# Pieces stored as often as the products need them: three stores a side, four loads of 48 rows a chunk

## What was changed

The DRAM tensor `piece_dram` gets six places of 8 rows a side where it had three, one for each product. A side is stored by three transfers of two pieces each (high and mid, high and mid again, and high with low), instead of one of three pieces; the bytes stored double, from 384 KB to 768 KB a side. The pieces stand in another order in SBUF (`PLACES`), so that each pair of pieces can be one transfer. A load is then 48 neighbouring rows: one for each side and half, four a chunk, with the same bytes as the twelve before. The loads of the keys' side wait for that side's stores alone, those of the queries' side for theirs. In POOL's order R1 moves behind Y5 and R2 behind Y7.

```diff
-Q_RUNS = ((0, 3, 1), (0, 2, 1), (0, 1, 1))
-K_RUNS = ((0, 3, 0), (1, 2, 0), (2, 1, 0))
+PLACES = ((1, 2, 0), (0, 2, 1))
+PRODUCTS = 6
+BOTH_ROWS = PRODUCTS * HD
...
-PLACE = "Y0 Y1 Z3 F3 S0 Y2 R0 Y3 S1 Y4 R1 Y5 S2 Y6 R2 Y7"
+PLACE = "Y0 Y1 Z3 F3 S0 Y2 R0 Y3 S1 Y4 Y5 R1 S2 Y6 Y7 R2"
...
-        piece = [[v[:, k, :] for k in range(PIECES)] for v in piece_all]
+        piece = [[v[:, at, :] for at in PLACES[1 - w % 2]] for w, v in enumerate(piece_all)]
...
-        piece_dram = nc.dram_tensor("piece_dram", [2, G, PIECES, HD, 2, PAIRS, GW], BF16).ap()
+        piece_dram = nc.dram_tensor("piece_dram", [2, G, PRODUCTS, HD, 2, PAIRS, GW], BF16).ap()
...
-        PACK_DMAS, SHIFT_DMAS = 2 * (len(Q_RUNS) + len(K_RUNS)), 2
-        STORE_DMAS = 1
+        PACK_DMAS, SHIFT_DMAS = 4, 2
+        STORE_DMAS = 3
...
+            def load_side(side, from_pairs, pairs, c, done):
+                for half in range(2):
+                    at = HALF * half
+                    src = piece_dram[side, c, :, :, half, from_pairs, :]
+                    sp.dma_start(packed[at:at + BOTH_ROWS, c, side, pairs, :],
+                                 src.rearrange("b d p n -> (b d) p n")).then_inc(done, 16)
...
                     w = 2 * g + 1 - side
                     sp.wait_ge(low_piece, w + 1)
                     dst = piece_dram[side, g].rearrange("b d two p n -> (d two p) b n")
-                    sp.dma_start(dst, piece_all[w]).then_inc(piece_out[w % 4], 16)
-                for w in (2 * g, 2 * g + 1):
-                    sp.wait_ge(piece_out[w % 4], 16 * STORE_DMAS * (w // 4 + 1))
+                    high_mid = piece_all[w][:, 1:3, :] if side == 0 else piece_all[w][:, 0:3:2, :]
+                    high_low = piece_all[w][:, 0:2, :]
+                    for k in range(2):
+                        part = dst[:, 2 * k:2 * k + 2] if side else dst[:, k:4:2]
+                        sp.dma_start(part, high_mid).then_inc(piece_out[w % 4], 16)
+                    sp.dma_start(dst[:, 4:6], high_low).then_inc(piece_out[w % 4], 16)
                 if g == G - 1:
                     sp.wait_ge(norm_mm, 2 * G)
-                load_packed(slice(0, PAIRS), slice(0, PAIRS), g, packed_in[g])
+                for side in (1, 0):
+                    w = 2 * g + 1 - side
+                    sp.wait_ge(piece_out[w % 4], 16 * STORE_DMAS * (w // 4 + 1))
+                    load_side(side, slice(0, PAIRS), slice(0, PAIRS), g, packed_in[g])
```

More of the change, by code:

```diff
@@ L46 @@
 PAIRS = H // 2
-SHIFT_ROW = sum(n for _, n, _ in Q_RUNS) * HD
+SHIFT_ROW = BOTH_ROWS
 MASK_ROW = SHIFT_ROW + 3
@@ L406, in _ @@
             load_template(slice(0, G - 1), template_in)
-            def load_packed(from_pairs, pairs, c, done):
[L410 to L418, removed]
+            def load_side(side, from_pairs, pairs, c, done):
[4 more added lines that the diff above has]
+                                 src.rearrange("b d p n -> (b d) p n")).then_inc(done, 16)
+            def load_packed(from_pairs, pairs, c, done):
+                for side in (1, 0):
+                    load_side(side, from_pairs, pairs, c, done)
             for g in range(G):
```

## The computation

```
x = x + 0.5 * ffn(layernorm(x))        # one-row "mha", layernorm, routed experts (8, one per row), layernorm
x = x + attn(layernorm(x))             # 16 heads of 8 numbers, causal by pages of 32 rows
x = x + 0.5 * ffn(layernorm(x))

attn:  q = rope(x @ wq);  k = rope((x @ w_down) @ wk_up);  v = (x @ w_down) @ wv_up
       scores = q k^T / sqrt(8), masked by page;  softmax;  @ v;  @ wo
```

## Where the time went without the edit

| what | value |
|---|---|
| time, median of 3 runs (range) | 433.54 us (433.34 to 440.18) |
| the profiled execution's own time | 434.74 us |
| its span, first to last instruction | 432.9 us |
| mean granted clock of PE | 0.967 of full speed |
| busy: PE, ACT, DVE, POOL | 92%, 75%, 45%, 32% of the span |
| moved by DMA | 21.39 MB, 14566 packets |

### One profiled run, no edit

The page is one execution under the profiler, slowest core; times in us unless marked ns, Lnnn a source line. Parts: engine busy times, 40 slices in busy tenths (PEclk is TensorE's granted clock), DMA queues, the critical chain, the costliest instruction groups (busy, mean ns, idle before and its releaser), DMA issues.

```text
span 432.9 us, 7578 instructions
## 1 busy us (share of the span) xinstructions
PE 396.3 (92%) x2718; PEld 131.9 (30%) x2718; DVE 193.4 (45%) x731; ACT 324.6 (75%) x458; POOL 137.2 (32%) x209
## 2 busy tenths in 40 slices
PE   7889989789779699999999999999999999999990
PEld 3577433244322123322222312221222222113540
DVE  3865687899552323322324221162332322334455
ACT  1245458376568869999999999999999999985131
POOL 1472778674350001300212210055122330125413
PEclk9999999899967969999999999999999999999997
DMA  6894700003614036181000000000000000000000
GB/s 133 255 363 67 86 2 2 0 31 89 155 48 111 18 109 166 52 116 50 2 2 1 2 2 2 0 2 27 0 2 0 2 26 0 2 2 0 26 0 25
DMA packets 14566, 21.39 MB, mean 49 GB/s; under 512 B 2496, under 2 KB 11392, under 8 KB 13440
## 3 DMA queue, kind: packets, MB, share of 16 engines
q1 hardware_dynamic: 14236, 20.76, 19.1%
q0 software_dynamic: 288, 0.10, 0.1%
HBM read 16.60 MB, written 4.26 MB: 48 GB/s over the span
## 4 chain that ended last, share of the span: by engine, by line
PE 55%; ACT 11%; DVE 9%; DMA 9%; issue 8%; POOL 5%; SPq 2%; ACTq 0%; DVEq 0%; POOLq 0%
PE ps L1335 22%; PE ps L1313 12%; ACT arena L721 9%; PE ps L1144 9%; DMA packed<-piece_dram 3%; PE ps L1082 2%; DMA piece_dram<-packed 2%; DMA row_dram<-shift_row 2%; DVE arena L836 1%; PE ps L1098 1%; DVE stats L746 1%; DMA x_tm<-in_x 1%; PE ps L1192 1%; SPq L417 1%; PE ps L1150 1%
## 5 line engine op out<-in xcount | busy, mean ns | idle before, releaser
L721 ACT ACTIVATE arena<-ps 128x1024 f32<-128x1024 f32 x272 | 254.0, 1058 | 15.3 <-PE ps L1313 14.4
L1335 PE MATMUL ps<-arena,v_st 128*9 128x512 f32 (+3 forms) x1280 | 147.0, 542 | 0.0
L1313 PE MATMUL ps<-packed 51*128 51x512 bf16 (+4 forms) x640 | 94.7, 359 | 7.8 <-issue 3.3
L497 POOL TENSOR_TENSOR rstd<-var_eps,neg_half 128x4 f32<-128x4 f32 x28 | 28.6, 1020 | 133.8 <-DVE var_eps L754 133.8
L1313 PEld LDWEIGHTS ps<-packed 51*128 51x128 bf16 (+1 forms) x640 | 23.2, 94 | 111.4 <-ACT arena L721 95.5
L516 POOL TENSOR_TENSOR arena<-trio 128x256 f32<-128x256 f32 x12 | 8.7, 728 | 96.3 <-DVE trio L836 96.3
L1335 PEld LDWEIGHTS ps<-arena,v_st 128*9 128x9 f32 x1280 | 20.8, 89 | 54.8 <-issue 38.9
L1144 PE MATMUL ps<-w,arena 128*128 128x512 f32 x64 | 31.6, 622 | 4.7 <-DVE arena L836 4.7
L836 DVE SCALAR_TENSOR_TENSOR trio<-ps,arena,trio 128x128 f32<-128x128 f32 x64 | 18.0, 344 | 39.1 <-PE ps L1144 37.2
L1144 PE MATMUL ps<-w,trio 128*128 128x512 f32 x64 | 34.1, 633 | 0.0
L672 ACT ACTIVATE arena<-ps,arena 128x128 f32<-128x128 f32 x64 | 18.0, 369 | 12.8 <-PE ps L1144 7.6
(11 more groups left out here) (146 smaller groups left out, 414.9 us busy)
## 6 DMA issues: line engine op xcount, KB each, us to landing
packed<-piece_dram SPq DMA_DIRECT2D x16, 192.0 KB
piece_dram<-packed SPq DMA_DIRECT2D x6, 384.0 KB, 4.3
packed<-in_w1T SPq DMA_DIRECT2D x8, 256.0 KB, 5.5
packed<-in_w SPq DMA_DIRECT2D x8, 256.0 KB, 5.7
trio<-in_rope SPq DMA_DIRECT2D x2, 1024.0 KB, 7.6
packed<-piece_dram SPq DMA_DIRECT2D x16, 128.0 KB
packed<-in_template SPq DMA_DIRECT2D x2, 720.0 KB, 12.5
x_tm<-in_x SPq DMA_DIRECT2D x4, 256.0 KB, 6.2
```

The costliest lines, as they stand in the source:

```text
L497: pool.tensor_tensor(rstd[:, t], var_eps[:, t], neg_half[:], ALU.pow).then_inc(ln_rstd[kind], 1)
L721: nc.scalar.activation(pexp[:, n % PB, :], ps[:, at:at + 2, :].rearrange("p b n -> p (b n)"), ACT.Exp, scale=SCALE).then_inc(run.exp_done, 1)
L1313: ins = pe.matmul(ps[:, 2 * (n % SLOTS) + b, col:col + w], tile_of(rows, 1, pair, j), packed[rows, c, 0, pair, q - GW * c:q - GW * c + w], ...
L1335: ins = pe.matmul(ps[32 * h:32 * h + VW, 6 + k % OB, q - GW * c:q - GW * c + w], v_st[:, j, GH * g + h, :], pexp[:, n % PB, 512 * b + col: ...
```

## A guess before measuring

Transfers were taken to bound the kernel only where pieces are made and fetched, 95 to about 182 us. Savings of 1.89 + 1.76 + 1.88 + 1.22 = 6.75 us gave 426.8 us after scaling to the median, range 425.0 to 430.6.

## Measured

Run time went down by 1.2%.

The changed kernel takes 431.58 us (median of 9 runs, 426.66 to 432.06); beside it the kernel before took 436.14 us (9 runs, 433.34 to 440.26). The ratio leaves out runs in a slower state, into which single executions fall, so it isn't the quotient of these two medians. It is **0.9882, with a 95% interval of 0.9842 to 0.9922**: faster, clear of the noise but by less than two per cent, and the gain is a quarter smaller than the forecast ratio said (426.8 / 433.54 = 0.9845). The forecast's sign held, its time didn't: 431.58 us is above the range of 425.0 to 430.6. The kernel before was slower beside it, too, than the 433.54 us from which the forecast started, and the ratio's interval holds the forecast's 0.9845 and ends just short of rival A's 0.9928. Which of the two came true is seen in the trace and not in the time.

What follows compares the result with a forecast made beforehand.

Steps and rivals of the forecast that it cites:

- rival A: Ahead of attention: S0 lands as late as now, only L930 and chunk 1 gain; 430.4 us, chance 0.13.
- Term 1: Shift-row store S0 lands in 6.3 us instead of 8.19, so Y3, R0 and I5 come sooner: -1.89 us.
- Term 2: PE's Q7 keeps the higher clock after a shorter wait, 1.81 us instead of 3.57: -1.76 us.
- Term 3: DVE's L930 in U6 becomes quick because Y5 is over before it begins: -1.88 us.
- Term 4: PE no longer waits for chunk 1's loads and reaches the branch sooner: -1.22 us.
- Costs at nothing: Doubled stores, fewer SP transfers, and R1 and R2 placed behind Y5 and Y7 were each priced at nothing.
- Rival B: Only chunk 1's wait goes, the change does nothing ahead of attention: 432.3 us, chance 0.06.
- Rival C: Behind the branch, chunk 3's stores land too late for C0, making the kernel slower: 439.1 us, chance 0.04.
- Rival D: PE's clock stays up into the first value products, gaining 1 to 2.5 us more: 424.3 to 425.8, chance 0.07.

Runs made afterwards that it cites:

- Experiment 2: The changed kernel with SP issuing chunk 0's four loads only after S0 has landed: 426.57 us, ratio 0.9801 to the kernel before.
- Experiment 1: The changed kernel with R0, and so POOL's wait for S0, moved behind Y3: 426.28 us, ratio 0.9821 to the kernel before.
- first profile: The first profiled execution of the changed kernel itself, nothing else altered: 431.29 us.
- experiment 3: The changed kernel with 12 idle products on PE ahead of Q7: 427.64 us, ratio 0.9834 to the kernel before.
- experiment 5: The kernel before with only POOL's new order (Y5 ahead of R1, Y7 ahead of R2), old transfers: 434.16 us, ratio 0.9999.
- control: The changed kernel measured once more, unaltered: 428.84 us, ratio 0.9898 to the kernel before.
- experiment 6: The changed kernel with POOL's old order (R1 ahead of Y5, R2 ahead of Y7), new transfers kept: 430.84 us, ratio 0.9948.
- experiment 7: The kernel before, old transfers, with only R0 moved behind Y3: 433.75 us, ratio 1.0025.

## Afterwards

### Why the prediction was wrong, point by point

- **Term 1 failed:** "With a balanced backlog that is over earlier I take a landing like the middle one: -1.89 us." S0 took 8.5 us, so the term was 0, its other bound: rival A. I had priced S0 by the middle one of the earlier trace rows. That was S1's 5.7 us, at a DMA share of 0.43 (116 to 120); S0 now runs at 1.08 (104 to 108) and 0.93 (108 to 112). I had taken the balance of the loads for relief, but it spreads the same 1.57 MB over all DMA engines while S0 is on its way. Experiment 2 shows the cause: 1.9 us without the loads beside it. Experiment 1 shows what waiting for S0 cost: 5.0 us of the first profile, the lower clock behind the wait included. How the loads hold S0 back inside the DMA engines no run here shows. The rule on the number of engines, which I cited for the loads from the Trainium skill ("DMA: Bandwidth & Descriptors", Why a DMA increments its semaphore by 16 and not by 1), fits the loads themselves (9.4 us at most, at a share near 1, for 13.57 at 0.12); that "by the rule term 1 below is earned in full" didn't follow from it. The rule that I cited for rival A from the Trainium skill ("SBUF — State Buffer", "Can I just issue two DMAs to hit both halves?"), that transfers at partitions 0 and 64 serialise, bears on the loads before as well, which stood in the same halves; no run here tests it.
- **Term 2 hung on term 1,** and that was said by its bound. Its size was right: 1.80 us in Q7 by experiment 3 (1.91 for 3.71), with 0.9 more in V3, which the prediction hadn't seen. But the lower clock came in some executions only: with idle times of 2.35 and 2.40 us ahead of Q7 it stayed up (experiment 5, control), with 2.48, 2.81 and 3.06 it fell (before, first profile, experiment 6). Between the two profiles of the changed kernel lie 3.1 us up to the first exponential (21.00 for 17.88), of which 2.7 are the clock in Q7 and V3. Its ratio lies between the forecast (0.9845) and A (430.4 / 433.54 = 0.9928). It isn't the whole spread of its times: experiment 1, in whose profile the clock stayed up in Q7, has runs from 423.7 to 429.2 us.
- **Term 3 was right in mechanism:** L930 fell from 2.04 to 0.15 us. In the first profile only part of it arrived, since V3 at half clock took its place and S0 landed 0.33 us later: 0.49 us from S0 to the first exponential. The reason given for it (Y5's new place) wasn't needed with the new transfers: with the old order L930 is at 0.15 as well (experiment 6), because S1 lands early enough there for Y5 to be over before U begins.
- **Term 4: the wait went, as said, but it isn't what the loads are worth.** In the first profile PE's last product ahead of the branch came 0.67 us sooner after the first exponential (146.41 for 148.54, less the 1.46 us by which the exponentials began sooner), of 1.22 forecast, and the issue at the branch took 3.40 us for 3.00. With the old loads, though, PE waits at chunk 1 for most of what is gained ahead: 4.60 us in experiment 5 and 2.23 in experiment 7, and neither is faster than the kernel before. So terms 1 to 3 can be earned only with the new loads, and the prediction counted just the 1.22 us for them.
- **Costs at nothing.** The doubled stores are hidden, as said. R1 and R2 were named as of no account; that holds for where they now stand, but without R2's move the sixth exponential waits 2.78 us (experiment 6).
- **Rival B** fell with the wait of PE for `packed`. **Rival C** didn't come: the copy of step C0 waits for PE, not for a transfer, as the timeline of DVE in the first profile shows (4.80 us for the store before):

```profile
175.53 0.81 DVE L1019 TENSOR_SCALAR trio<-ps,g1c 128x512 f32<-128x512 f32 x1 [4.45 <-PE ps L1105]
```

- **Rival D** is part of the spread: the control's 24 exponentials ran without a gap, and its stretch from the first exponential to behind the branch took 23.90 us for 25.51.
- **The sum as a whole** was sized right: with R0 behind Y3 the way from S0's issue to behind the branch is 7.0 us shorter than before (40.25 for 47.27), for the 6.75 forecast. The step that failed is that the change by itself would make S0 land sooner.

What stays open: what besides the idle time decides whether the clock falls ahead of Q7. In the two executions in which it stayed up after such a wait its mean in 80 to 92 us had been 0.72, in the three in which it fell 0.86 or 1.00; five executions are too few to call that a cause. The 1.67 us behind the branch go with the clock there (0.79 for 0.60 in the 8 us behind it) and with C0's wait, which is 0.35 us shorter; no experiment separates the two, and profiles of the new transfers differ there by 1.5 us among themselves.

### What to carry to other kernels

A small transfer on which an engine stands in order is priced by what is under way on the DMA engines beside it, and spreading a big transfer evenly didn't make it quicker here (S0 took 8.1 to 8.5 us with the old loads and 8.1 to 9.2 with the new ones): move the waiting step behind the work that doesn't need it, or hold the big transfer until the small one has landed. When a wait for data is removed, its length in the trace isn't what the faster data is worth; ask as well where the data lands if everything ahead of it gets quicker. Cut traces at events that both kernels have, before comparing sums: here up to 3.3 us of difference lay ahead of S0's issue.

### What the hardware showed that I had not expected

A store of 16 KB from POOL's queue took 1.9 us with the DMA engines idle (a share of 0.02, experiment 2) and 8.1 to 9.2 us beside dense loads of 8 KB rows. Nearly the same idle time of PE left the granted clock up once (2.40 us, control) and was followed by half clock once (2.48, kernel before), where Q7 to N6 took 3.57 us for 1.91. The stage up to S0's issue, some 104 us in which the granted clock was at times down in 80 to 92 us, differed by up to 3.3 us between single executions.
